# Int8 attention: the masked stage's output rounding and projection in another place, and the residual with one VectorE step less

### What does this kernel compute?

```python
def quant_act(x):
    ...
    q = jnp.clip(_ste_round(x / s), -127.0, 127.0)
    return (q, s, jnp.sum(q, axis=-1, keepdims=True))

def quant_linear(q, s, qsum, w, b):
    ...
    acc = jnp.einsum('bnk,ok->bno', q, qw) - qsum * zw
    return acc * (s * sw) + b
...
a = attn(q, k, v)
a8, sa, sma = quant_act(a)
x = x + quant_linear(a8, sa, sma, wo1, bo1)
h = layer_norm(x, ln2_g, ln2_b, 1e-05)
...
a = attn(q, k, v, mask[:, None, :, :])
a8, sa, sma = quant_act(a)
x = x + quant_linear(a8, sa, sma, wo2, bo2)
```

### What was edited?

In both stages the projected output goes through one VectorE step less: `y` is made from PSUM with both scales at once, and GpSimd adds the bias (to a new tile, `y2`) and then `x`. In the masked stage VectorE and ScalarE divide and round the output of element i-1 at the end of pass i (before: at the start of pass i+1, ahead of the rounding of the rows), TensorE turns it before the scores and projects it behind the turned output (before: behind the rows and at the end), and the turned masks stand two before the turned maxima and two behind (before: three and one).

```diff
@@ GpSimd
                             def output_of():
-                                if O_:
-                                    round_pool(g, j, jw, b, C, t_int, t_hi, t_cor)
+                                if T_:
+                                    round_pool(g, i - 1, w, b, C, t_int, t_hi, t_cor)
...
+                            rstd_of()
+                            rows_of()
                             if own:
-                                rstd_of()
-                                rows_of()
                                 output_of()
...
                             if N4:
                                 norm_pool_b(g, i + 4, u, s)
+                            if not own:
+                                output_of()
                             if O_:
+                                g.wait_ge(*y_sw.after(j))
+                                if later(j, 1):
+                                    g.wait_ge(*x_new.after(j - 1))
+                                g.tensor_tensor(y2[:], y[:], bo[:], ALU.add).then_inc(y_res.up(), 1)
                                 g.wait_ge(*y_res.after(j))
-                                g.tensor_tensor(xb(j), y[:], bo[:], ALU.add).then_inc(x_new.up(), 1)
+                                g.tensor_tensor(xb(j), y2[:], xb(j), ALU.add).then_inc(x_new.up(), 1)
@@ VectorE
-                            if O_:
+                            def output_of():
+                                m = i - 1
...
+                            rows_of()
+                            if T_ and own:
+                                output_of()
                             if F:
...
                             if N4:
                                 norm_vector_b(v, i + 4, u, s)
+                            if T_ and not own:
+                                output_of()
                             if O_:
                                 v.wait_ge(*out_proj.after(j))
                                 if later(j, 1):
-                                    v.wait_ge(*x_new.after(j - 1))
-                                v.tensor_tensor(y[:], ps[:, 7, 0:C], swo[:], ALU.mult).then_inc(y_sw.up(), 1)
-                                v.wait_ge(*y_sw.after(j))
-                                v.scalar_tensor_tensor(out=y[:], in0=y[:], scalar=b.s[:, jw:jw + 1], in1=xb(j),
-                                                       op0=ALU.mult, op1=ALU.add).then_inc(y_res.up(), 1)
+                                    v.wait_ge(*y_res.after(j - 1))
+                                v.scalar_tensor_tensor(out=y[:], in0=ps[:, 7, 0:C], scalar=b.s[:, jw:jw + 1], in1=swo[:],
+                                                       op0=ALU.mult, op1=ALU.mult).then_inc(y_sw.up(), 1)
@@ ScalarE
                             if T_ and not own:
                                 output_up(i - 1)
+                            if O_ and not own:
+                                divided_up()
                             if N and not own:
                                 round_scalar(act, i + 3, w, a, C, n_round, n_int, act_turned)
...
                                 act.copy(mT[:].rearrange("p c q -> p (c q)"), ps[:, TOP, :]).then_inc(top_up.up(), 1)
+                            if T_ and not own:
+                                round_scalar(act, i - 1, w, b, C, t_round, t_int, oa_turned)
@@ TensorE (turn_divided and project_output hold the lines that stood in place before)
                             if T_ and not own:
                                 values(i - 1, w)
+                            if O_ and not own:
+                                turn_divided()
                             if S:
...
                             if T_ and not own:
                                 turn_output(i - 1)
+                            if O_ and not own:
+                                project_output()
                             if N:
...
                             if S and not own:
                                 pe.wait_ge(*added.after(k, 0))
                                 all_masks(w, 0, 2)
-                                pe.wait_ge(*added.after(k, 1))
-                                all_masks(w, 2, 3)
                             if S:
                                 pe.wait_ge(*maxed_all.after(k))
                                 head_turns(TOP, hd[:, w, 0:H, :].rearrange("p h d -> p (h d)")).then_inc(top_turned.up(), 1)
                             if S and not own:
-                                all_masks(w, 3, 4)
+                                all_masks(w, 2, 4)
```

More of the change, by code:

```diff
@@ L1250, in int8 @@
                 y = sb(st, "y", [128, C])
+                y2 = sb(st, "y2", [128, C])
                 if not own:
@@ L1331, in output_of @@
                             def output_of():
-                                if O_:
-                                    round_pool(g, j, jw, b, C, t_int, t_hi, t_cor)
+                                if T_:
+                                    round_pool(g, i - 1, w, b, C, t_int, t_hi, t_cor)
+                            if S and not own:
+                                g.wait_ge(*mask_in.after(i + 1))
+                                hold(g)
+                                g.tensor_scalar(mask[:, w], mask[:, w], ROOT, None, ALU.mult).then_inc(mask_up.up(), 1)
+                            rstd_of()
+                            rows_of()
                             if own:
-                                rstd_of()
-                                rows_of()
                                 output_of()
[L1338 to L1345, removed]
                             if F:
@@ L1382, in rows_of @@
                                     round_vector(v, i + 3, w, s.row[:, w, :], a, normed, n_amax, n_s, n_rs, n_round, n_int)
-                            if own:
-                                rows_of()
-                            if O_:
+                            def output_of():
+                                m = i - 1
                                 heads_o = ps[:, 6, :].rearrange("p (h d) -> p h d", d=HP)
-                                v.wait_ge(*o_turned.after(j))
+                                v.wait_ge(*o_turned.after(m))
                                 v.reciprocal(rec[:], heads_o[:, :, D:D + 1]).then_inc(o_rec.up(), 1)
-                                v.wait_ge(*o_rec.after(j))
+                                v.wait_ge(*o_rec.after(m))
                                 v.tensor_tensor(by_slot(o[:].rearrange("p (h d) -> p h d", d=D)),
@@ L1394, in body @@
                                                 ALU.mult).then_inc(o_done.up(), 1)
-                                round_vector(v, j, jw, o[:], b, o_done, t_amax, t_s, t_rs, t_round, t_int)
-                            if not own:
-                                rows_of()
+                                round_vector(v, m, w, o[:], b, o_done, t_amax, t_s, t_rs, t_round, t_int)
+                            rows_of()
+                            if T_ and own:
+                                output_of()
                             if F:
@@ L1444, in output_up, with divided_up @@
                                 act.copy(oT[:].rearrange("p c q -> p (c q)"), ps[:, 6, :]).then_inc(o_up.up(), 1)
+                            def divided_up():
+                                act.wait_ge(*oa_turned.after(j))
+                                if later(j, 1):
+                                    act.wait_ge(*out_proj.after(j - 1))
+                                turned_copy(act, oaT, 7, True, oa_up, CA)
                             if S:
@@ L1461, in body @@
                                 round_scalar(act, i + 3, w, a, C, n_round, n_int, act_turned)
-                            if O_:
-                                round_scalar(act, j, jw, b, C, t_round, t_int, oa_turned)
+                            if T_ and own:
+                                round_scalar(act, i - 1, w, b, C, t_round, t_int, oa_turned)
                             if T_ and not own:
                                 output_up(i - 1)
+                            if O_ and not own:
+                                divided_up()
                             if N and not own:
@@ L1472, in body @@
                                 turned_copy(act, actT[:, w], 4, True, act_up, CA)
[L1473 to L1477, removed]
+                            if O_ and own:
+                                divided_up()
                             if A and own:
@@ L1510, in turn_output, with turn_divided, project_output @@
                                 head_turns(6, oT[:].rearrange("p c q -> p (c q)")).then_inc(o_turned.up(), 1)
+                            def turn_divided():
+                                pe.wait_ge(*t_cor.after(j))
+                                if later(j, 1):
+                                    pe.wait_ge(*y_sw.after(j - 1))
+                                turn(pe, 7, b.int8[:, jw], True, CA).then_inc(oa_turned.up(), 1)
```

(6 more changed lines are left out.)

### What does the profiler show before the change?

One profiled execution on the slowest core, in us unless ns is written; L12 is line 12 of the kernel. 1 busy time (PEld: TensorE's weight loads), 2 busy tenths in 40 slices (PEclk: granted clock), 3 DMA queues, 4 the chain that ended last, 5 costly groups with the idle time before them and its releaser, 6 DMA issues. The chain is left out here.

```text
span 7984.6 us, 175662 instructions
## 1 busy us (share of the span) xinstructions
PE 6188.7 (78%) x58872; PEld 3975.0 (50%) x58872; DVE 4228.6 (53%) x8016; ACT 3578.4 (45%) x9034; POOL 2280.8 (29%) x3324
## 2 busy tenths in 40 slices
PE   3688878888788899999999883237784227699999
PEld 2455545554233567777777652124452114444455
DVE  4078867776788213443444466667655766621111
ACT  0156644443455113443444347986425996511111
POOL 0056644443455000000000245531244541111110
PEclk8789988888555899999999995559996559999999
DMA  4400011111000451111111122322233322200000
GB/s 140 137 1 0 0 26 40 39 41 34 9 0 0 140 192 49 36 37 39 37 37 36 54 93 102 112 86 72 77 131 112 110 92 73 78 6 12 9 9 12
DMA packets 353752, 461.48 MB, mean 58 GB/s; under 512 B 119680, under 2 KB 229312, under 8 KB 353376
## 3 DMA queue, kind: packets, MB, share of 16 engines
q1 hardware_dynamic: 353632, 459.90, 18.6%
HBM read 264.71 MB, written 195.05 MB: 58 GB/s over the span
## 5 line engine op out<-in xcount | busy, mean ns | idle before, releaser
L2049 ACT ACTIVATE junk<-ps,bias,const 128x128 bf16<-128x128 f32 x2048 | 959.3, 1348 | 6.2 <-DVE bias L2003 6.2
L2049 ACT ACTIVATION_READ_ACCUMULATOR junk<-ps,bias,const 128x1 f32 x2048 | 937.2, 1094 | 0.0
L2078 PE MATMUL ps<-kT,qT 32*128 32x128 bf16 x2048 | 155.4, 302 | 676.0 <-ACT qT L2062 440.1
L1985 POOL TENSOR_SCALAR nat<-nat,const 128x288 f32<-128x288 f32 x384 | 546.7, 1433 | 406.2 <-DMA nat<-qkv_dram 390.5
L2313 PE MATMUL ps<-actT,wu 128*128 128x512 f32 x1152 | 515.9, 600 | 3.4 <-ACT actT L2295 3.4
L2078 PEld LDWEIGHTS ps<-kT,qT 32*128 32x128 bf16 x2048 | 88.1, 125 | 743.2 <-ACT junk L2049 702.6
L2286 ACT ACTIVATE gel<-ps,bu 128x512 f32<-128x512 f32 x144 | 92.0, 684 | 806.0 <-PE ps L2320 806.0
L2000 DVE TENSOR_REDUCE negm<-ps 128x8 f32<-128x1024 f32 x256 | 313.5, 1225 | 254.8 <-PE ps L2078 254.4
L2599 POOL COPY row<-x 128x288 f32 (+1 forms) x128 | 54.8, 429 | 1295.2 <-PE ps L2711 1294.9
L351 POOL TENSOR_TENSOR row<-row,gain 128x288 f32<-128x288 f32 x320 | 254.2, 794 | 512.4 <-DVE row L346 512.4
L2652 ACT ACTIVATE P<-ps 128x2048 f32<-128x2048 f32 x128 | 240.5, 1879 | 352.3 <-PE ps L2695 352.3
(11 more groups left out here) (286 smaller groups left out, 15951.2 us busy)
## 6 DMA issues: line engine op xcount, KB each, us to landing
qkv_dram<-nat SPq DMA_DIRECT2D x128, 432.0 KB, 2.4
nat<-qkv_dram SPq DMA_DIRECT2D x128, 432.0 KB, 3.3
v_dram<-vs SPq DMA_DIRECT2D x96, 512.0 KB, 3.0
q_dram<-hd SPq DMA_DIRECT2D x128, 384.0 KB, 2.4
hd<-q_dram SPq DMA_DIRECT2D x128, 256.0 KB, 2.6
kt_dram<-ks SPq DMA_DIRECT2D x96, 256.0 KB, 2.2
hv<-v_dram SPq DMA_DIRECT2D x128, 136.0 KB
hd<-v_dram SPq DMA_DIRECT2D x64, 256.0 KB, 2.7
```

What stands on the lines that cost most here:

```text
L1985: last = g.tensor_scalar(r, r, const[:, 3 + m:4 + m], const[:, 8 + m:9 + m], ALU.mult, ALU.max)
L2049: last = act.activation(junk[:, n, :], ps[:, 2 * h + b_, 128 * c:128 * c + 128], ACT.Exp, bias=bias[:, u, n:n + 1], scale=const[:, 6:7], a ...
L2078: last = pe.matmul(ps[:, j, 128 * c:128 * c + 128], qT[r, u, c, :], kT[r, u, c, :], start=True, stop=True, skip_group_check=True)
```

### How fast was the old version?

| what | value |
| --- | --- |
| median of three runs | 7983.38 us (7969.24 to 7986.75) |
| profiled execution: time / span | 7986.38 us / 7984.6 us |
| self-attention, one pass (VectorE's L1425 at 703.88 and at 713.89) | 10.01 us |
| masked attention, one pass (TensorE's L1561 at 1504.19 and at 1517.80) | 13.61 us |
| busy share of the span: TensorE / VectorE / ScalarE / GpSimd | 78% / 53% / 45% / 29% |

### What was expected?

Self-attention was taken as bounded by a VectorE-TensorE ring (37 us to win), masked attention by TensorE's order (13.61 to 12.7 us a pass, 55 us); from 7983.38 us this gave 7,893 us, between 7,860 and 7,935.

### What happened to the run time?

Change in run time: -1.2%.

The changed kernel takes 7880.98 us, median of three runs (7876.14 to 7886.61), against 7983.38 before: ratio 0.9877, 95% interval 0.9854 to 0.9899, so about 102 us faster (ratios, here and below, are against the kernel before). 7,893 was forecast, between 7,860 and 7,935.

A forecast was written before the change was run, and what follows sets the result against it.

The forecast's parts named there:

- two terms: The forecast gains of the two stages: self-attention 37 us, masked attention 55 us.
- the filled waits: Masked attention, TensorE: turning the divided output fills the 0.58 us wait before the scores, its projection the 1.12 us wait for rows.
- a ring of steps: Masked attention: scores 1.17, sums 2.34, maximum 2.29, later steps and hand-overs make 12.7 us a pass, winning 0.9.
- The hand-overs: Masked attention: about 0.3 us a pass, added to the 12.4 us of the other steps.
- TensorE works about 11.9 of 13.61 us a pass: Masked attention before the change: TensorE's work in a pass, the rest being waits before scores and for rounded rows.
- a wait of its own: Masked attention, TensorE: masks two and two around the turned maxima open a new wait; no size given for it.
- 0.6 us a pass of 10.01: Self-attention, VectorE: the shorter residual frees 1.1 us, of which about 0.6 counts, times some 62 passes: 37 us.
- GpSimd's extra addition, about 0.8, falls where GpSimd has room: Self-attention: the addition GpSimd takes on, about 0.8 us, was given no cost in the forecast.
- The way to slower: Masked attention: late output work queues behind GpSimd's additions, TensorE waits 2.2 us before every scores, about 8,030 us; slower: chance 0.02.

### Why was the prediction right, with two terms wrong that made up for each other?

The whole was forecast within 12 us, partly by luck: self-attention won about 30 us less than forecast and masked attention about 40 us more, and the two nearly cancel. Each stage is timed from VectorE's first row maximum in it to the 64th.

**The main cause is TensorE's granted clock in the masked attention.** Before, TensorE waited 1.12 us for the rounded rows in a pass of 13.61 us, and from about 0.4 us behind that wait its granted clock stood at 0.50 (1.2 GHz) for some 3 us, in which it wrote most of the mask into the banks. After, the stage has 0.99 in place of 0.88, the eight mask matmuls take 3.86 us in place of 5.28, and the stage takes 757.1 us in place of 851.6. With only six matmuls a pass added in the two waits of the old order, and nothing moved, the stage took 768.8 us at 0.99: the old order at the full clock already has 82.8 of the 94.5 us. The Trainium skill, "TensorE: Matmul & The Clock Gate", Part 1, says that the array's clock has two states, 1.2 and 2.4 GHz, and that activity releases the lower one; the stretches at 0.50 and 1.00 here agree. The prediction did not speak of the clock; it had the gain come from the filled waits themselves.

**Masked attention was forecast to win 55 us and won 94.5.** The forecast summed a ring of steps, each waiting for the one before: scores, sums, maximum, turn of the maxima, two masks, turn of the queries, turned scores, exponential. It came to 12.7 us a pass. The ring was named rightly, and the trace closes it at 11.97 us. The step that failed is the size of TensorE's terms: they were added with their whole durations, though the next begins before they end. From start to start the turn of the maxima takes 0.49 us, not 0.60, two masks 1.72 (1508.92 to 1510.64), not 2.1, and the turn of the queries 0.53, not 0.65; that is 0.61 of some 0.75 us. The hand-overs, put at 0.3, are 0.16. The lower clock is not in the 2.1: it is about twice the 1.02 us of the one mask behind the turned maxima, which ran at 1.00. Where the clock misled is the sentence that TensorE works about 11.9 of 13.61 us a pass, which takes that work as fixed: at the full clock TensorE is busy 10.41 of the 11.97.

**That the new order would open a wait of its own was right.** TensorE waits 1.44 us for the maximum. With three masks ahead of the turned maxima and one behind, instead of two and two, that wait is 0.19 us, the stage takes 721.4 us and the kernel 7851.3, so the split is a cost inside the change and no part of the gain.

**Self-attention was forecast to win 37 us and won 7.1.** The forecast was 0.6 us a pass of 10.01. Two things were missing. First, the step "GpSimd's extra addition, about 0.8, falls where GpSimd has room" failed: GpSimd has room, but VectorE does not run freely beside it. The rounding of the rows takes 0.86 us in the mean where it took 0.37. With the addition of `x` left out it is back at 0.37, and a pass at the full clock takes 9.40 us, the 0.6 less that was forecast; with the addition it takes 9.72 to 9.81. The collision is not new but moved: in the kernel before, the second step of the residual took 1.02 us beside a GpSimd addition in self-attention and 0.52 in the masked stage, where none ran beside it. The Trainium skill, "SBUF — State Buffer", section "Who interferes with whom", says that a VectorE `tensor_scalar`, which this rounding is, can run in a mode that needs a pair of ports shared with GpSimd, and that the one that starts second then waits for the whole instruction of the other; the trace agrees, with the addition starting 0.06 us ahead of a rounding of 0.90 us, which ends 0.17 us after it.

Second, the clock took more than before. In the changed kernel most passes take 9.72 to 9.81 us, but one in five takes 11.6 to 11.7. With four matmuls added in TensorE's wait for the rows, the clock is 1.00 throughout, nearly all passes take 9.68 to 9.82 us, and the stage takes 612.5 us in place of 643.9: it loses 31.4 us to the clock. The kernel before lost some too (most of its passes take 10.01 to 10.09 us, but about every fourth 10.85), about 21 us by the excess of its long passes over 10.05, an estimate. So of the 30 us that were missing, roughly 20 went to the slower rounding and 10 to the clock, by these figures. One long pass of the changed kernel (row maxima, starts 9.80 and then 11.66 us apart, and a stretch in the second):

```profile
866.10 2.28 DVE L1420 TENSOR_REDUCE hd<-ps 128x16 f32<-128x2048 f32 x1
875.90 2.27 DVE L1420 TENSOR_REDUCE hd<-ps 128x16 f32<-128x2048 f32 x1
...
887.56 2.28 DVE L1420 TENSOR_REDUCE hd<-ps 128x16 f32<-128x2048 f32 x1
```

```profile
880.00:884.00 4.00, 4.00 (x46) 2.95 (x45) 2.36 (x7) 1.76 (x4) 3.51 (x6) 0.69 0.00 0
```

**The way to slower did not come.** It had TensorE wait 2.2 us for the rounded output ahead of the scores. In the pass of the changed kernel, GpSimd is through with the rounded output at 1512.12 us, before the exponential begins at 1512.41, and TensorE, after the values, turns it at 1513.86 without waiting for it.

**What the parts are worth.** The shorter residual alone, in the old order, gives 7974.17 us: 7 us in self-attention and nothing in the masked stage. With the whole change except TensorE's two moves (the turn of the divided output and its projection stay in their old places), the kernel takes 7916.22 us and the masked stage runs at a granted clock of 0.99: VectorE's and ScalarE's late rounding and the masks two and two already bring the clock back. TensorE's two moves then save another 37.4 us of the stage (794.5 to 757.1), about as much as the two and two masks cost it (35.7).

**What stays open.** What about a stretch makes the clock fall. The length of the waits alone does not decide it: with TensorE's two moves left out, it waits 0.58 and 1.47 us in a pass and keeps 1.00, while the kernel before waited 0.58 and 1.12 and lost it.

### What carries over to other kernels?

Before a matmul's duration from a trace goes into a sum, read the granted clock of the very stretch that it comes from: a term measured at 0.50 shrinks when the clock comes back (six mask matmuls, most of them at 0.50, went from 4.26 to 2.84 us), and a stage can lose to a lower clock what a faster VectorE won. A few matmuls that nobody reads, put into a wait, tell in one run whether the clock or the order costs the time. Sum a ring by the starts of its steps, not by their whole durations, and see what runs on VectorE beside a step that is moved to GpSimd.

### What did the runs show of the hardware that was not expected?

Added work made both stages faster: by 82.8 us in masked attention (six matmuls a pass on the kernel before) and by 31.4 us in self-attention (four a pass on the changed kernel), each time with the granted clock going to 0.99 or 1.00.

A shorter path on VectorE came with a lower clock: with GpSimd's addition of `x` left out, and VectorE's rounding fast again, self-attention's granted clock was 0.86 in place of 0.91, and the stage took 643.4 us in place of 643.9.

VectorE's rounding of a 128x288 row tile took 370 ns in the mean without a GpSimd addition of 0.79 us beside it, and 860 ns with it.
